# Two-layer cross-attention and mixture-of-experts kernel: the layer-1 combine re-ordered, and the residual rows kept in SBUF

## The chip, the core and the metric

The kernel runs on one core of a Trainium2 chip. The metric is the device time of one execution in microseconds (us). The engines have the profile's names: PE (TensorE matmul; PEld its weight loads), DVE (VectorE), ACT (ScalarE), POOL (GpSimd), SP (SyncE, which only issues DMAs here).

## The reference, cut to what matters

Two layers, each an attention block and a mixture of experts (MoE), on `x` of 64 x 64 x 256 (batch, channels, positions). LayerNorm is over the last axis, 256 wide.

```python
x = x + L0_xattn(layernorm(x), ctx, ...)     # 8 heads of 8 channels, rotary, output projection
x = x + L0_ffn(layernorm(x), ...)            # 64 experts, 8 chosen per token: comb = sum(one_hot * top_w)
x = x + L1_xattn(layernorm(x), ctx, ...)     # the same without rotary and output projection
x = x + L1_ffn(layernorm(x), ...)            # 64 experts, 8 per token, a capacity of 128 per expert
```

A token is one of the 4096 rows (batch, channel) of 256 values. The result of the first MoE for a token is the sum of eight expert rows, each times its weight, plus the row that went into the block.

## The kernel before

The program has four phases: attention of layer 0, experts of layer 0, attention of layer 1, experts of layer 1. An attention phase handles 32 pairs of batches; a pair is a tile of 128 rows x 256. It is a software pipeline. `LAG` gives each stage its delay in steps (load 0, comb 1, front 2, stack 3, smax 4, attn 5, back 6, route 7, place 8, post 9), so that step `s0` does each stage for another pair; there are 32 + 9 steps, and stage `attn` is on from step 5.

Within a step every engine has its own program, written out by hand in 16 units `u` (0 to 15). Unit `u` begins with one score product and one transposed score product on PE, one maximum on DVE (`red`, L1024) and one exponential on ACT (L832). The remaining small instructions are hung behind a chosen unit with `if u == ...`. An engine runs its program in order, so an instruction that waits holds all behind it. PE may be three maxima ahead of DVE (three `psS` banks) and two exponentials ahead of ACT (two `psE` banks). GpSimd has no units; its order is that of `body`, and `PACE` says after which exponential each of its eight indirect DMAs goes out.

What the change touches, in layer 1:
- **combine** (stage comb): GpSimd gathers eight expert rows per token into `yg` one step ahead (L712, offsets in `posb`, which DVE copies out of `row_all` at u 0, L1066). ACT multiplies them by their weights into `ys` (L838, units 1 to 8; `COMB` is the first). DVE sums them in four instructions at units 10 to 13 (`SUM` = 10): 4 rows with 4 (L1117), 2 with 2 (L1120), plus the residual `xin` (L1125), the last two (L1130), which gives `x2`. Its statistics follow at u 14 (L1203).
- **front**: GpSimd makes 1/sqrt(variance) (L725 to L730), ACT normalises `x2` to `xn` (u 6, L874), PE projects it, ACT writes `qk` and its first bf16 part (u 11, L898). GpSimd subtracts to get `rem` (L750), ACT rounds that to the second part (u 13, L907, waits for `rem`), GpSimd subtracts again for the third (L757). These two subtractions are "GpSimd's parts". On GpSimd they stand behind all eight gathers.
- **the residual**: `x2` is stored to `x2_d` in DRAM and loaded again as `xres` four steps later, where `x1` is formed (L1090). In layer 0 `x` itself is loaded twice, as `xin` and as `xres` (L1175).
- **routing**: `posi`, `rank` (L1095, L1096), `xr` weights (L1150), `rankf` (L1102), and the list of tokens `id_acc` (L1182 to L1186, which also steps `tok0`).

In layer 0 the eight indirect DMAs are scatters with offsets `posi` (L1113), which DVE writes beside the same values in `row_all` (L1114).

Of the kernel before, what the change touches and what calls it, by code (L numbers as in the profile page):

```python
# [31 lines left out]
P = 128  # L32
# [47 lines left out]
PACE = ((0, 2, 4, 6, 8, 10, 12, 14), (1, 2, 3, 5, 6, 7, 9, 10))  # L80

COMB = 1
SUM = 10
# [11 lines left out]
class Step:  # L95
# [8 lines left out]
    def buf(self, stage):  # L104
        return (self.s0 - LAG[stage]) % NB

# [53 lines left out]
def build(nc, x, ctx, tables, wts, out):  # L160
    stack = ExitStack()
    with stack:
# [15 lines left out]
        x2_d = dram("x2_d", (TOKENS, T))  # L178
# [24 lines left out]
        tok0 = sb("tok0", [P, 1])  # L203
# [45 lines left out]
        x2 = [ab(f"x2_{b}", [P, T]) for b in range(NB)]  # L249
        ctx_t = [ab(f"ctx{b}", [P, T]) for b in range(NB)]  # L250
        xres = [ab(f"xres{b}", [P, T]) for b in range(NB)]
# [40 lines left out]
        posb = [ab(f"posb{b}", [P, K], I32) for b in range(NB)]  # L292
# [40 lines left out]
        d_x, d_ctx, d_xres = sems("d_x"), sems("d_ctx"), sems("d_xres")  # L333
        d_parts, d_stack = sems("d_parts"), sems("d_stack")
        d_max = [sems("d_maxa"), sems("d_maxb")]
        d_x2, d_x1, d_xn, d_sent = sems("d_x2"), sems("d_x1"), sems("d_xn"), sems("d_sent")
# [21 lines left out]
        s_posb, s_match = sem("s_posb"), sem("s_match")  # L358
# [174 lines left out]
        def _(sp):  # L533
# [36 lines left out]
            def body(st):  # L570
# [6 lines left out]
                if st.on("attn"):  # L577

                    b, t = st.buf("attn"), st.pair("attn")
# [51 lines left out]
                if st.on("comb") and L == 1:  # L631
                    b, t = st.buf("comb"), st.pair("comb")
                    hold(sp, s_x2, st.n1("comb"))
                    sp.dma_start(x2_d[row(t), :], x2[b][:, :]).then_inc(d_x2[b], 16)
# [23 lines left out]
        def _(pool):  # L658
# [22 lines left out]
            def body(st):  # L681
# [8 lines left out]
                def scatter(k, unit):  # L690
                    if not st.on("post"):
                        return
                    b = st.buf("post")
                    if k == 0:
                        hold(pool, s_posi, st.n1("post"))
                        if st.s0 == LAG["post"] + PAIRS - 1:
                            pool.wait_ge(d_zero, 16 * CLEARS)
                    else:
                        paced(unit)
                    g.indirect_dma_start(xs_d[:, :], bass.IndirectOffsetOnAxis(posi[b][:, k:k + 1], 0),  # L700
                                         xr[b][:, 0:T], None).then_inc(d_sent[b], 16)

                def gather(k, unit):
                    if not st.on("load"):
                        return
                    b = st.buf("load")
# [5 lines left out]
                    g.indirect_dma_start(yg[:, k, :], None, y0_d[:, :],  # L712
                                         bass.IndirectOffsetOnAxis(posb[b][:, k:k + 1], 0)).then_inc(d_yg, 16)

                def moved(k, unit):
                    (scatter, gather)[L](k, unit)
# [14 lines left out]
                moved(0, PACE[L][0])  # L731
                for k in (1, 2, 3):
                    moved(k, PACE[L][k])
                if st.on("front"):
                    b = st.buf("front")
                    if L == 0:
# [3 lines left out]
                for k in (4, 5) if L == 0 else (4, 5, 6, 7):  # L740
                    moved(k, PACE[L][k])
                if st.on("front"):
# [4 lines left out]
                    if L == 1:  # L747
                        hold(pool, s_qr, st.n("front"))
                    hold(pool, s_p3, last(st, "front"))
                    g.tensor_tensor(rem[:, :, :], qk[b][:, :, :], parts[b][:, :, 0, :], ALU.subtract).then_inc(s_rem, 1)  # L750
                if L == 0:
                    moved(6, PACE[L][6])
                if st.on("front"):
                    b = st.buf("front")
                    hold(pool, s_p2, st.n("front"))
                    hold(pool, s_rem, st.n("front"))
                    g.tensor_tensor(parts[b][:, :, 2, :], rem[:, :, :], parts[b][:, :, 1, :], ALU.subtract).then_inc(s_p3, 1)  # L757
                if L == 0:
                    moved(7, PACE[L][7])
# [37 lines left out]
        def _(act):  # L797
# [5 lines left out]
            def body(st):  # L803
# [18 lines left out]
                for u in range(UNITS):  # L822
# [10 lines left out]
                    if L == 1 and COMB <= u < COMB + K and st.on("comb"):  # L833
# [11 lines left out]
                    if L == 1 and u == 3 and st.on("post"):  # L845
# [25 lines left out]
                    if u == 6 and st.on("front"):  # L871
                        b = st.buf("front")
                        wait(act, s_qp, last(st, "front", back=NB))
                        a.activation(xn[b][:, :], (xin, x2)[L][b][:, :], ACT.Identity, bias=rstd[:, 1, 0:1],  # L874
                                     scale=rstd[:, 0, 0:1]).then_inc(s_xn, 1)
                    if u == 6 and st.on("route"):
# [66 lines left out]
        def _(dve):  # L943
# [43 lines left out]
            v_.memset(tok0[:, :], 0.0)  # L987
# [29 lines left out]
            def body(st):  # L1017
# [43 lines left out]
                for u in range(UNITS):  # L1061
                    if st.on("smax"):
                        red(u)
                    if u == 0 and L == 1 and st.on("load"):
                        hold(dve, d_yg, st.n1("load", 16 * K, 0) - 32 * K)
                        v_.tensor_copy(posb[st.buf("load")][:, :], row_all[:, row(st.pair("load"), K)])\  # L1066
                          .then_inc(s_posb, 1)
# [17 lines left out]
                    if L == 1 and u == 8 and st.on("back"):  # L1085
                        b = st.buf("back")
                        dve.wait_ge(s_ntp, st.n("back"))
                        dve.wait_ge(d_xres[b], st.nbuf("back"))
                        wait(dve, d_x1[b], lastbuf(st, "back"))
                        v_.scalar_tensor_tensor(x1[b][:, :], psM[item_bank(1, "NT")][:, 0:T], bias[:, 8:9],  # L1090
                                                xres[b][:, :], ALU.add, ALU.add).then_inc(s_x1, 1)
                    if u == 9 and st.on("place") and L == 1:
# [5 lines left out]
                    if u == 10 and st.on("smax"):  # L1098
                        split_max("smax", 0)
                    if u == 10 and st.on("place") and L == 1:  # L1100
# [8 lines left out]
                    if u == 8 and st.on("place") and L == 0:  # L1109
                        b = st.buf("place")  # L1110
                        dve.wait_ge(s_chosen, st.n1("place"))
                        hold(dve, d_sent[b], st.nbuf1("place", 16 * K) - 16 * K)
                        v_.tensor_scalar(posi[b][:, :], chosen[b][:, :], -CHOSEN, None, ALU.add).then_inc(s_posi, 1)  # L1113
                        v_.tensor_scalar(row_all[:, row(st.pair("place"), K)], chosen[b][:, :], -CHOSEN, None, ALU.add)  # L1114
                    if L == 1 and u == SUM and st.on("comb"):
                        dve.wait_ge(s_comb, st.n1("comb", K))
# [4 lines left out]
                    if L == 1 and u == SUM + 2 and st.on("comb"):  # L1121
                        b = st.buf("comb")
                        ch.join("two")
                        dve.wait_ge(d_x[b], st.nbuf("comb"))
                        ch.add(v_.tensor_tensor(ys[:, 0, :], ys[:, 0, :], xin[b][:, :], ALU.add), "one")  # L1125
                    if L == 1 and u == SUM + 3 and st.on("comb"):
                        b = st.buf("comb")
                        ch.join("one")
                        wait(dve, d_x2[b], st.nbuf1("comb") - 16)
                        v_.tensor_tensor(x2[b][:, :], ys[:, 0, :], ys[:, 1, :], ALU.add).then_inc(s_x2, 1)  # L1130
# [12 lines left out]
                    if u == 9 and st.on("place"):  # L1143
# [26 lines left out]
                    if L == 0 and u == 12 and st.on("back"):  # L1170
                        b = st.buf("back")
                        dve.wait_ge(s_wo, st.n("back"))
                        dve.wait_ge(d_xres[b], st.nbuf("back"))
                        wait(dve, d_x1[b], lastbuf(st, "back"))
                        v_.scalar_tensor_tensor(x1[b][:, :], psM[item_bank(0, "WO")][:, 0:T], bias[:, 4:5], xres[b][:, :],  # L1175
                                                ALU.add, ALU.add).then_inc(s_x1, 1)
                    if L == 1 and u == 13 and st.on("post"):
# [3 lines left out]
                        ch.join()  # L1181
                        ch.add(v_.scalar_tensor_tensor(id_acc[:, :], ps[:, 0:E], tok0[:, 0:1], id_acc[:, :],  # L1182
                                                       ALU.mult, ALU.add))
                        ch.join()
                        ch.add(v_.tensor_scalar(tok0[:, :], tok0[:, :], float(P), None, ALU.add))
                        v_.tensor_tensor(id_acc[:, :], ps[:, E:2 * E], id_acc[:, :], ALU.add).then_inc(s_list, 1)  # L1186
                        dve.wait_ge(s_list, st.n1("post"))
                    if u == 13 - 2 * L and st.on("back"):
# [8 lines left out]
                    if u == (9, 14)[L] and st.on("comb"):  # L1197
# [5 lines left out]
                        ch.add(v_.bn_stats(stats[:, 0, :], (xin, x2)[L][b][:, :]), "stats0")  # L1203
# [413 lines left out]
```

## Time and profile before

| what | value |
|---|---|
| median of 3 runs | 2235.93 us (2235.29 to 2240.8) |
| the profiled execution's own time | 2231.69 us |
| its span, first to last instruction | 2229.9 us |
| busy, share of the span | PE 77%, DVE 67%, ACT 59%, PEld 51%, POOL 44% |
| mean granted TensorE clock | 0.933 of full |

The span is what the profile covers; 1.8 us lie around it. A share over the whole span is a mean over four phases with different limits, so the phases are read apart: attention of layer 0 ends near 680 us, experts of layer 0 near 1170 us, attention of layer 1 near 1987 us.

### The profile page before, as it was taken

The numbers are of one execution on the slowest core, as the hardware profiler recorded it, in microseconds if no ns is written. First come the engines' busy times: TensorE is split into PE (matmuls) and PEld (weight loads), VectorE is DVE, ScalarE is ACT, GpSimd is POOL, SyncE is SP. The second block draws the span as 40 slices with busy tenths as digits, with TensorE's granted clock in tenths as the row PEclk, the third lists the DMA queues.
The fourth block names the chain that finished last, engine by engine and source line by source line (L and its number), as shares of the span: only waits on it lengthen the run. The fifth ranks groups of instructions, "written<-read, shape, count | busy, mean of one in ns | idle before, by whom it ended". The sixth has DMA issues, their size and how long they took to land. (4 is left out here: it accounts for less than half of the span.)

```text
span 2229.9 us, 45225 instructions
## 1 busy us (share of the span) xinstructions
PE 1711.6 (77%) x12724; PEld 1132.3 (51%) x12879; DVE 1487.9 (67%) x4525; ACT 1315.4 (59%) x3396; POOL 990.1 (44%) x1114
## 2 busy tenths in 40 slices
PE   4998898989855999999990677777777777856551
PEld 2555555555434788888880334334444344535441
DVE  5888888888852455555333788888898888953331
ACT  1776776667642566666662677777777777741120
POOL 4266666666662000000006655555554554137883
PEclk9999999999986999999995899999999999977996
DMA  5678777777627966666654767666566566348856
GB/s 143 157 210 224 212 196 199 198 193 198 179 94 218 320 196 202 197 196 199 197 176 126 183 162 188 173 173 167 140 167 164 143 169 143 101 118 194 187 100 110
DMA packets 413090, 390.99 MB, mean 175 GB/s; under 512 B 46641, under 2 KB 385073, under 8 KB 412849
## 3 DMA queue, kind: packets, MB, share of 16 engines
q1 hardware_dynamic: 341888, 259.97, 43.9%
q0 software_dynamic: 37904, 90.22, 16.1%
q10 hardware_dynamic: 33056, 37.90, 5.8%
q8 instruction: 113, 1.85, 0.4%
q14 instruction: 129, 1.05, 0.2%
HBM read 233.74 MB, written 170.16 MB: 181 GB/s over the span
## 5 line engine op out<-in xcount | busy, mean ns | idle before, releaser
L832 ACT ACTIVATE prob<-psE 128x512 f32<-128x512 f32 x1024 | 604.8, 599 | 327.6 <-PE psE L1405 274.6
L1024 DVE TENSOR_REDUCE mx<-psS 128x2 f32<-128x512 f32 x1024 | 687.0, 677 | 143.8 <-PE psS L1394 85.8
L712 POOL DMA_INDIRECT yg<-y_d,posb x256 | 272.4, 1064 | 704.0 <-DVE posb L1066 489.3
L1405 PE MATMUL psE<-q,k 128*128 128x256 bf16 x2048 | 400.3, 278 | 52.3 <-ACT prob L832 30.1
L1394 PE MATMUL psS<-k,q 128*128 128x512 bf16 x869 | 339.0, 392 | 91.5 <-DVE mx L1024 67.9
L1510 PE MATMUL psE<-wt,xgT 128*128 (+1 forms) x1536 | 328.5, 338 | 1.4 <-ACT xgT L924 1.3
L1346 DVE TENSOR_TENSOR hid<-sil,psE 128x96 f32<-128x96 f32 x384 | 97.8, 255 | 340.2 <-ACT sil L929 316.1
L700 POOL DMA_INDIRECT xs_d<-xr,posi x256 | 251.3, 982 | 128.2 <-ACT prob L832 80.3
L1405 PEld LDWEIGHTS psE<-q,k 128*128 128x128 bf16 x2048 | 186.4, 99 | 208.4 <-ACT prob L832 65.6
L1421 PE MATMUL psO<-prob,v 128*32 128x256 f32 x4096 | 286.7, 399 | 1.7 <-ACT osb L813 1.7
L924 ACT COPY xgT<-psS 128x256 f32<-128x256 f32 x384 | 144.8, 377 | 206.1 <-PE psS L1504 147.9
L1510 PEld LDWEIGHTS psE<-wt,xgT 128*128 128x128 f32 x1536 | 249.7, 196 | 7.4 <-issue 5.2
L1504 PE MATMUL psS<-ident,xg 128*128 128x128 f32 x768 | 155.2, 284 | 111.9 <-DMA xg<-xn_d,idx 72.9
L1522 PE MATMUL psM<-wt,hT 96*128 (+1 forms) x768 | 234.9, 388 | 0.0
L1394 PEld LDWEIGHTS psS<-k,q 128*128 128x128 bf16 x1024 | 103.9, 102 | 233.4 <-DVE mx L1024 105.9
L1504 PEld LDWEIGHTS psS<-ident,xg 128*128 128x128 f32 x768 | 104.8, 144 | 173.4 <-DMA xg<-xn_d,idx 81.0
L933 ACT COPY y_all<-psM 128x256 f32<-128x256 f32 x320 | 119.1, 372 | 86.5 <-PE psM L1522 85.6
L1421 PEld LDWEIGHTS psO<-prob,v 128*32 128x32 f32 x4096 | 110.0, 112 | 103.1 <-issue 54.6
L929 ACT ACTIVATE sil<-psE 128x96 f32<-128x96 f32 x384 | 96.3, 251 | 92.2 <-PE psE L1510 84.1
L838 ACT ACTIVATE ys<-yg,w_all 128x256 f32<-128x256 f32 x256 | 126.8, 502 | 27.6 <-DMA yg<-y_d,posb 27.6
L1522 PEld LDWEIGHTS psM<-wt,hT 96*128 96x128 f32 x768 | 119.2, 196 | 15.6 <-issue 0.4
L1436 PE MATMUL psM<-xn,proj_q 128*128 128x256 f32 x128 | 47.1, 452 | 87.0 <-ACT xn L874 79.0
(218 smaller groups left out, 2714.9 us busy)
## 6 DMA issues: line engine op xcount, KB each, us to landing
xg<-xs_d SPq DMA_DIRECT2D x320, 128.0 KB, 2.6
y_d<-y_all SPq DMA_DIRECT2D x320, 128.0 KB, 2.3
q<-q_stack_d SPq DMA_DIRECT2D x128, 256.0 KB
k<-k_stack_d SPq DMA_DIRECT2D x128, 256.0 KB
wt<-in_gu ACTq DMA_DIRECT2D x128, 192.0 KB
q_stack_d<-parts SPq DMA_DIRECT2D x64, 192.0 KB
k_stack_d<-parts SPq DMA_DIRECT2D x64, 192.0 KB
wt<-in_dn ACTq DMA_DIRECT2D x128, 96.0 KB
```

The lines of the kernel that those rows point to most:

```text
L700: g.indirect_dma_start(xs_d[:, :], bass.IndirectOffsetOnAxis(posi[b][:, k:k + 1], 0), xr[b][:, 0:T], None).then_inc(d_sent[b], 16)
L712: g.indirect_dma_start(yg[:, k, :], None, y0_d[:, :], bass.IndirectOffsetOnAxis(posb[b][:, k:k + 1], 0)).then_inc(d_yg, 16)
L832: a.activation(prob[gr][:, u % 4, :], psE[ring][:, :], ACT.Exp, scale=SCALE).then_inc(s_exp, 1)
L838: a.mul(ys[:, k, :], yg[:, k, :], w_all[:, bass.ds(st.pair("comb") * K + k, 1)]).then_inc(s_comb, 1)
L924: a.copy(xgT[st.buf("X", 2)][:, :, :].rearrange("p c t -> p (c t)"), psS[st.buf("X", 2)][:, 0:2 * P]).then_inc(s_xgT, 1)
L1024: v_.tensor_reduce(mx[b][:, bg // 4, :].rearrange("p (h r) -> p h r", h=2)[:, :, (bg % 4) * 2 + tt], psS[(UNITS * (st.s0 - LAG["smax"]) + ...
L1394: m_.matmul(psS[(UNITS * (st.s0 - LAG["smax"]) + u) % 3][:, :], q2[b][:, bg, tt * P:(tt + 1) * P], k2[b][:, bg, :], start=True, stop=True) ...
L1405: ins = m_.matmul(psE[ring][:, i * T:(i + 1) * T], k2[b][:, bg, hh * T + i * P:hh * T + (i + 1) * P], q2[b][:, bg, :], start=True, stop=True)
L1421: ins = m_.matmul(psO[32 * j:32 * j + 32, (q % 2) * T:(q % 2 + 1) * T], v[b][:, i, 4 * q + j, :], prob[gr][:, j, i * T:(i + 1) * T], start ...
L1504: ins = m_.transpose(psS[i][:, c * P:(c + 1) * P], xg[b][:, c * P:(c + 1) * P], ident[:, :])
L1510: ins = m_.matmul(psE[i][:, 0:2 * I], xgT[i][:, c, :], weights_of(st, "GU", table, P, 2 * I * c, 2 * I), start=(c == 0), stop=(c == 1))
L1522: m_.matmul(psM[i][:, 0:T], hT[i][:, :], weights_of(st, "D", table, I, 4 * I, T), start=True, stop=True).then_inc(s_yp, 1)
```

## The change

In short:
- `KEEP = 8` buffers `x2` hold the residual rows from where they are made (layer 0: loaded; layer 1: summed) to where `x1` is formed. `x2_d`, `xres`, their DMAs and their waits go.
- Layer 1's combine: one of the eight products and the residual become one DVE instruction at u 5, `ys[7] = yg[7] * w + xin`; ACT makes seven products, at units 0 to 6; the three sums left stand at units 9, 10, 11; the statistics of `x2` at u 12.
- GpSimd in layer 1: with `attn` on, the gathers, then the parts, and the first part now also waits for `x2` of the same step (`s_x2`). With `attn` off (steps 2 to 4 among them) the parts stand ahead of the gathers.
- The offsets of scatters and gathers are read from `row_all`; `posb` goes, and `posi` in layer 0; `tok0` becomes a constant.
- `rank` and the `xr` weights move from u 9 to u 12, `rankf` from 10 to 13, the `hote` product on ACT from 3 to 10, `xr` on ACT from 6 to 8, statistics of `x1` from 11 to 12; in layer 0 `w_all` from 9 to 8.

```diff
-PACE = ((0, 2, 4, 6, 8, 10, 12, 14), (1, 2, 3, 5, 6, 7, 9, 10))
-COMB = 1
-SUM = 10
+KEEP = 8
+PACE = ((0, 2, 4, 6, 8, 10, 12, 14), (1, 2, 3, 4, 5, 6, 7, 9))
+COMB = 0
+SUM = 9
...
+    def kept(self, stage):
+        return (self.s0 - LAG[stage]) % KEEP
...
                 hold(sp, s_xn, last(st, "load", back=NB))
-                sp.dma_start(xin[b][:, :], (x, x1_d)[st.L][row(t), :]).then_inc(d_x[b], 16)
+                if st.L == 0:
+                    hold(sp, s_x1, last(st, "load", back=KEEP))
+                    sp.dma_start(x2[st.kept("load")][:, :], x[row(t), :]).then_inc(d_x[b], 16)
+                else:
+                    sp.dma_start(xin[b][:, :], x1_d[row(t), :]).then_inc(d_x[b], 16)
...
-                    hold(sp, s_x1, last(st, "attn", back=NB))
-                    if L == 1:
-                        hold(sp, d_x2[b], st.nbuf1("attn"))
-                    sp.dma_start(xres[b][:, :], (x, x2_d)[L][row(t), :]).then_inc(d_xres[b], 16)
...
-                    hold(sp, s_x2, st.n1("comb"))
-                    sp.dma_start(x2_d[row(t), :], x2[b][:, :]).then_inc(d_x2[b], 16)
...
-                    if k == 0:
-                        hold(pool, s_posb, st.n1("load"))
-                    if st.s0 > LAG["load"]:
-                        hold(pool, s_comb, st.n1("load", K, k + 1 - K))
+                    if k < K - 1:
+                        wait(pool, s_comb, st.n1("load", K - 1, k + 2 - K))
+                    else:
+                        wait(pool, s_sum, st.n1("load", 1, 0))
                     paced(unit)
...
+                def remainder():
...
+                        hold(pool, s_qr, st.n("front"))
+                        if st.on("comb") and st.on("attn"):
+                            pool.wait_ge(s_x2, st.n1("comb"))
                     hold(pool, s_p1, st.n("front"))
                     hold(pool, s_p3, last(st, "front"))
                     g.tensor_tensor(rem[:, :, :], qk[b][:, :, :], parts[b][:, :, 0, :], ALU.subtract).then_inc(s_rem, 1)
...
+                elif st.on("attn"):
+                    for k in range(K):
+                        gather(k, PACE[L][k])
+                    remainder()
+                    third_part()
+                else:
+                    remainder()
+                    third_part()
+                    for k in range(K):
+                        gather(k, PACE[L][k])
...
-                        hold(dve, d_sent[b], st.nbuf1("place", 16 * K) - 16 * K)
-                        v_.tensor_scalar(posi[b][:, :], chosen[b][:, :], -CHOSEN, None, ALU.add).then_inc(s_posi, 1)
-                        v_.tensor_scalar(row_all[:, row(st.pair("place"), K)], chosen[b][:, :], -CHOSEN, None, ALU.add)
+                        v_.tensor_scalar(row_all[:, row(st.pair("place"), K)], chosen[b][:, :], -CHOSEN, None, ALU.add)\
+                          .then_inc(s_posi, 1)
+                    if L == 1 and u == 5 and st.on("comb"):
+                        b, t = st.buf("comb"), st.pair("comb")
+                        dve.wait_ge(d_yg, st.n1("comb", 16 * K))
+                        dve.wait_ge(d_x[b], st.nbuf("comb"))
+                        wait(dve, s_x2, st.n1("comb", 1, 0))
+                        v_.scalar_tensor_tensor(ys[:, K - 1, :], yg[:, K - 1, :], w_all[:, t * K + K - 1:t * K + K],
+                                                xin[b][:, :], ALU.mult, ALU.add).then_inc(s_sum, 1)
...
-                    if L == 1 and u == SUM + 2 and st.on("comb"):
...
-                        ch.add(v_.tensor_tensor(ys[:, 0, :], ys[:, 0, :], xin[b][:, :], ALU.add), "one")
-                    if L == 1 and u == SUM + 3 and st.on("comb"):
...
-                        v_.tensor_tensor(x2[b][:, :], ys[:, 0, :], ys[:, 1, :], ALU.add).then_inc(s_x2, 1)
...
+                        v_.tensor_tensor(x2[st.kept("comb")][:, :], ys[:, 0, :], ys[:, 1, :], ALU.add).then_inc(s_x2, 1)
```

## Rows read from the trace of the kernel before

**Rows 1.** windows: length, busy PE, PEld, DVE, ACT, POOL; clock, DMA share, GB/s
```profile
38.00:608.00 570.00, 511.46 (x4288) 297.60 (x4361) 476.89 (x1377) 390.12 (x921) 353.31 (x421) 1.00 0.74 197
1172.00:1244.00 72.00, 13.12 (x35) 6.03 (x37) 31.72 (x56) 22.03 (x50) 51.78 (x58) 0.55 0.58 151
1244.00:1896.00 652.00, 487.49 (x3979) 259.69 (x4046) 561.80 (x1397) 483.68 (x1133) 334.78 (x385) 0.94 0.65 163
```

**Rows 2.** waits by total, 1244 to 1896 us: us in total, times, longest
```profile
PEld psS L1394 <- DVE mx L1024: 78.9, 63, 2.1
...
DVE mx L1024 <- PE psS L1394: 35.9, 27, 4.8
ACT parts L907 <- POOL rem L750: 34.5, 21, 1.8
```

**Rows 3.** VectorE in order of time, one layer-1 step: start us, duration us
```profile
1666.34 0.69 DVE L1024 TENSOR_REDUCE mx<-psS 128x2 f32<-128x512 f32 x1
1666.94 0.16 DVE L1066 COPY posb<-row_all 128x8 int32<-128x8 int32 x1
1667.01 0.69 DVE L1024 TENSOR_REDUCE mx<-psS 128x2 f32<-128x512 f32 x1
...
1677.37 0.69 DVE L1024 TENSOR_REDUCE mx<-psS 128x2 f32<-128x512 f32 x1 [1.82 <-issue]
...
1683.40 1.51 DVE L1125 TENSOR_TENSOR ys<-ys,xin 128x256 f32<-128x256 f32 x1
1684.83 0.68 DVE L1024 TENSOR_REDUCE mx<-psS 128x2 f32<-128x512 f32 x1
1685.43 1.35 DVE L1130 TENSOR_TENSOR x<-ys 128x256 f32<-128x256 f32 x1
1686.70 0.27 DVE L1182 SCALAR_TENSOR_TENSOR id_acc<-psM,tok,id_acc 128x64 f32<-128x64 f32 x1
...
1689.63 0.69 DVE L1024 TENSOR_REDUCE mx<-psS 128x2 f32<-128x512 f32 x1
```

**Rows 4.** GpSimd in order of time, the same step
```profile
1683.45 1.17 POOL L750 TENSOR_TENSOR rem<-qk,parts 128x512 f32<-128x512 f32 x1
1685.35 1.15 POOL L757 TENSOR_TENSOR parts<-rem,parts 128x512 bf16<-128x512 f32 x1 [0.73 <-ACT parts L907]
```

**Rows 5.** ScalarE in order of time, the same step
```profile
1670.37 0.60 ACT L832 ACTIVATE prob<-psE 128x512 f32<-128x512 f32 x1 [0.23 <-PE psE L1405]
...
1684.65 0.62 ACT L907 CAST parts<-rem 128x512 bf16<-128x512 f32 x1 [1.71 <-POOL rem L750]
```

**Rows 6.** tile ys, 1262 to 1900 us: ns min/median/max, first, last start
```profile
L1130 DVE TENSOR_TENSOR x<-ys x28: 407/1347/1351, 1263.1 to 1897.9; 128x256 f32<-128x256 f32 x28
```

**Rows 7.** VectorE in order of time, a step without combine
```profile
1901.17 1.28 DVE L1024 TENSOR_REDUCE mx<-psS 128x2 f32<-128x512 f32 x2
...
1918.41 0.69 DVE L1024 TENSOR_REDUCE mx<-psS 128x2 f32<-128x512 f32 x1
```

**Rows 8.** one line's instructions, L1113 of layer 0: ns min/median/max
```profile
L1113 DVE TENSOR_SCALAR posi<-chosen x32: 161/325/540, 111.8 to 658.5; 128x8 int32<-128x8 f32 x32
```

**Rows 9.** GpSimd in order of time, steps 2 and 3 of layer 1
```profile
1208.28 0.95 POOL L712 DMA_INDIRECT yg<-y_d,posb  x1 [0.30 <-issue]
1209.25 1.16 POOL L750 TENSOR_TENSOR rem<-qk,parts 128x512 f32<-128x512 f32 x1
1211.14 1.15 POOL L757 TENSOR_TENSOR parts<-rem,parts 128x512 bf16<-128x512 f32 x1 [0.73 <-ACT parts L907]
...
1225.17 1.17 POOL L750 TENSOR_TENSOR rem<-qk,parts 128x512 f32<-128x512 f32 x1
```

**Rows 10.** ScalarE in order of time, step 3 of layer 1
```profile
1211.09 2.10 ACT L838 ACTIVATE ys<-yg,w_all 128x256 f32<-128x256 f32 x5
...
1214.04 0.60 ACT L874 ACTIVATE xn<-x,rstd 128x256 f32<-128x256 f32 x1
...
1216.72 0.60 ACT L898 CAST parts<-qk 128x512 bf16<-128x512 f32 x1
```

More of the change, by code:

```diff
@@ L248, in build @@
         xin = [ab(f"xin{b}", [P, T]) for b in range(NB)]
-        x2 = [ab(f"x2_{b}", [P, T]) for b in range(NB)]
+        x2 = [ab(f"x2_{b}", [P, T]) for b in range(KEEP)]
         ctx_t = [ab(f"ctx{b}", [P, T]) for b in range(NB)]
-        xres = [ab(f"xres{b}", [P, T]) for b in range(NB)]
         xn = [ab(f"xn{b}", [P, T]) for b in range(NB)]
@@ L699, in scatter @@
                         paced(unit)
-                    g.indirect_dma_start(xs_d[:, :], bass.IndirectOffsetOnAxis(posi[b][:, k:k + 1], 0),
+                    g.indirect_dma_start(xs_d[:, :], bass.IndirectOffsetOnAxis(row_all[:, row(st.pair("post") * K + k, 1)], 0),
                                          xr[b][:, 0:T], None).then_inc(d_sent[b], 16)
@@ L705, in gather @@
                         return
-                    b = st.buf("load")
-                    if k == 0:
-                        hold(pool, s_posb, st.n1("load"))
-                    if st.s0 > LAG["load"]:
-                        hold(pool, s_comb, st.n1("load", K, k + 1 - K))
+                    if k < K - 1:
+                        wait(pool, s_comb, st.n1("load", K - 1, k + 2 - K))
+                    else:
+                        wait(pool, s_sum, st.n1("load", 1, 0))
                     paced(unit)
                     g.indirect_dma_start(yg[:, k, :], None, y0_d[:, :],
-                                         bass.IndirectOffsetOnAxis(posb[b][:, k:k + 1], 0)).then_inc(d_yg, 16)
-                def moved(k, unit):
-                    (scatter, gather)[L](k, unit)
+                                         bass.IndirectOffsetOnAxis(row_all[:, row(st.pair("load") * K + k, 1)], 0)).then_inc(d_yg, 16)
                 if st.on("front") or st.on("route"):
@@ L730, in body, with rotated @@
                     g.tensor_tensor(rstd[:, 1, :], below[:, :], rstd[:, 0, :], ALU.mult).then_inc(s_rstd, 1)
[L731 to L736, printed above, removed]
+                def rotated():
+                    if L == 0 and st.on("front"):
+                        b = st.buf("front")
                         hold(pool, s_qr, st.n("front"))
@@ L739, in body @@
                         g.tensor_tensor(qk[b][:, :, :], rope[:, 0, :, :], rope[:, 1, :, :], ALU.add).then_inc(s_qk, 1)
-                for k in (4, 5) if L == 0 else (4, 5, 6, 7):
-                    moved(k, PACE[L][k])
-                if st.on("front"):
+                def remainder():
+                    if not st.on("front"):
+                        return
                     b = st.buf("front")
@@ L873, in body @@
                         wait(act, s_qp, last(st, "front", back=NB))
-                        a.activation(xn[b][:, :], (xin, x2)[L][b][:, :], ACT.Identity, bias=rstd[:, 1, 0:1],
+                        a.activation(xn[b][:, :], x2[st.kept("front")][:, :], ACT.Identity, bias=rstd[:, 1, 0:1],
                                      scale=rstd[:, 0, 0:1]).then_inc(s_xn, 1)
-                    if u == 6 and st.on("route"):
+                    if u == (6, 8)[L] and st.on("route"):
                         b = st.buf("route")
@@ L1063, in body @@
                         red(u)
[L1064 to L1067, printed above, removed]
                     if u == 0 and L == 1 and st.s0 == 0:
@@ L1087, in body @@
                         dve.wait_ge(s_ntp, st.n("back"))
-                        dve.wait_ge(d_xres[b], st.nbuf("back"))
                         wait(dve, d_x1[b], lastbuf(st, "back"))
                         v_.scalar_tensor_tensor(x1[b][:, :], psM[item_bank(1, "NT")][:, 0:T], bias[:, 8:9],
-                                                xres[b][:, :], ALU.add, ALU.add).then_inc(s_x1, 1)
-                    if u == 9 and st.on("place") and L == 1:
+                                                x2[st.kept("back")][:, :], ALU.add, ALU.add).then_inc(s_x1, 1)
+                    if u == 12 and st.on("place") and L == 1:
                         b = st.buf("place")
@@ L1142, in body @@
                         ch.add(v_.reciprocal(den[:, 1:2], den[:, 0:1]), "inv")
-                    if u == 9 and st.on("place"):
+                    if u == (8, 12)[L] and st.on("place"):
                         b = st.buf("place")
@@ L1180, in body @@
                         dve.wait_ge(s_lsp, st.n1("post"))
[L1181 to L1185, printed above, removed]
+                        wait(dve, s_list, st.n1("post", 1, 0))
+                        ch.add(v_.scalar_tensor_tensor(id_acc[:, :], ps[:, 0:E], float(P * st.pair("post")), id_acc[:, :],
+                                                       ALU.mult, ALU.add), "ids")
+                        ch.join("ids")
                         v_.tensor_tensor(id_acc[:, :], ps[:, E:2 * E], id_acc[:, :], ALU.add).then_inc(s_list, 1)
-                        dve.wait_ge(s_list, st.n1("post"))
-                    if u == 13 - 2 * L and st.on("back"):
+                    if u == 13 - L and st.on("back"):
                         b = st.buf("back")
```

59 lines of the change are left out of this document (27 added, 32 removed).

## The prediction, made before the change was run

> **What bounds the kernel now.** I read the phases first, since the four have different limits, and then the stretch that the change is about. In the attention of layer 0 PE is busy 511.5 of 570 us, 90% [rows 1]. In the steady part of layer 1's attention, 1244 to 1896 us, DVE leads with 561.8 of 652 us (86%), PE has 75%, ACT 74%, POOL 51% [rows 1]. The stretch before it, 1172 to 1244 us, is the pipeline filling: POOL is busy 51.8 of 72 us and PE 13 [rows 1]. The change works on these last two, so there the sum is made.
>
> Then the waits: in the steady part PE's weight loads wait 78.9 us for DVE's maxima, DVE waits 35.9 us for PE, ACT waits 34.5 us, in 21 pieces, for GpSimd's `rem` [rows 2]. So DVE holds the others up more than they hold it, and once a step ACT stands for `rem`.
>
> Then one step in order of time. It starts at 1666.34 and the next at 1689.63, 23.29 us [rows 3]. Up to the maximum of unit 8 at 1677.37 there are 11.03 us, with DVE idle 1.82 us at their end: I call this part A. From there to 1689.63 DVE has no idle time: part B, 12.26 us [rows 3]. In B two additions of 128x256 take 1.51 and 1.35 us [rows 3], where the shortest of their kind takes 0.41 [rows 6]. GpSimd's `rem` starts 0.05 us behind the first and ends at 1684.62, its third part starts 0.08 us ahead of the second and ends at 1686.50 [rows 3, 4]: both additions last until about 0.27 us after GpSimd's instruction. They stand still while it runs.
>
> **The sums (steady steps).** Taken from start to next start, since instructions overlap.
> - The residual's addition leaves B: 1684.83 - 1683.40 = 1.43 us [rows 3].
> - The last addition no longer meets GpSimd, as `rem` now waits for its result. It holds DVE 1686.70 - 1685.43 = 1.27 us now and some 0.35 us when free (0.41 less the overlap of 0.06 seen behind each maximum): -0.92 [rows 3, 6].
> - `tok0` and `posb`: 0.07 us each (posb is 1667.01 - 1666.94) [rows 3]: -0.14, half of it in B.
> - The product with the residual at u 5 is new: about 0.4 us, an estimate from the free addition [rows 6] of the same size. It lies in A, where DVE's 1.82 us of idle time covers it [rows 3]. Without that cover it costs 0.4. ACT's eighth product goes.
> - New collisions. `rem` begins right behind `x2`, at DVE's u 11. A maximum (0.60) later DVE is at `rank` and the `xr` weights, moved to u 12. `posi` of layer 0, 8 elements from SBUF to SBUF, is such an instruction: 0.325 us in the median against 0.161 at least [rows 8], because GpSimd's rotary addition ends beside it. With `rem` 1.16 us long, `rank` is stopped from 0.6 us after `x2` to about 1.2, so 0.53 us. The third part starts 0.73 us behind `rem` [rows 4] and lasts 1.15; DVE's `rankf`, moved to u 13, reaches it about 0.3 us before its end: 0.33. Together +0.86. Bounds: nothing, if integer instructions of 8 and 16 elements pass, and 2.3, the whole of both parts. I take 0.86, what the order of the instructions gives.
> - Part A keeps its length but for `posb`: it hangs on the chain exponential 4, product, `v`, `qk`, `xn`, PE's projection and values, maximum 8. `hote`'s departure from u 3 gives nothing, as exponential 4 waits for PE anyway, 0.23 us [rows 5]. The ACT instructions moved to u 8 and u 10 (about 1.2 us) lie in B, where ACT stands 1.71 us for `rem` [rows 5]; after the change that wait is nearly gone. Bounds: 0 and -0.6 (one product and `hote` fewer on the chain).
>
> The Trainium skill, "SBUF — State Buffer", section "Who interferes with whom", states that a DVE copy, cast or tensor_scalar can take the port pair shared with GpSimd, that an instruction with two SBUF inputs collides with a GpSimd instruction that reads SBUF, and that whoever comes second waits for the whole instruction. By that rule the 0.86 us stands; the trace agrees for two-input additions (1.51 against 0.41) and for one tensor_scalar, and no row shows an integer one or the cast. If these pass, the sum is 24 us lower.
>
> Per step: 1.43 + 0.92 + 0.14 - 0.86 = 1.63 us. PE's clock averages 0.94 in this stretch [rows 1], a loss of 12% of the time at the lower level, seen behind PE's waits for DVE; shorter waits should give back a little, and I take 0.15 us. That is 1.8 us in each of the 28 steps with everything on (x28, starts 1263.1 to 1897.9, mean 23.5) [rows 6]: **-50 us**. A check that DVE's work is what counts: a step without combine lasts 1918.41 - 1901.17 = 17.24 us [rows 7].
>
> **The filling of the pipeline.** With `attn` off the parts now come ahead of the gathers. Steps 2 to 4 have a front and no `attn`. Before, a step there lasts 1225.17 - 1209.25 = 15.92 us, and GpSimd goes from gathers to `rem` without a gap [rows 9]; the chain to the first part (products at 1211.09, `xn` at 1214.04, first part from 1216.72 to 1217.32) ran beside the gathers [rows 10]. After, it is in series: last gather to first product 1.9 (1208.28 + 0.95 to 1211.09), products to first part 6.2, `rem` to third part's end 3.0 (1209.25 to 1212.29), eight gathers at 0.95 + 0.30 each 10.0 [rows 9, 10]: 21.1 us. The next step's products need these gathers landed, and the next gathers stand behind parts that need these products. So +5.2 in each of three steps, and something for the third step's slower landing beside the stack loads: **+17 us**, between 15 and 20. Nothing hides it, since POOL is the phase's bound.
>
> **Layer 0** is PE's: `posi` gone leaves `row_all` to be stopped in its place, `xres` and its 128 KB go from SP and the DMA queues, which nothing waits for. 0, within 3 us. `x2_d`'s store and load in layer 1 go from SP; SP's wait for `s_x2` held the stack's writes, which now go out about 2 us earlier, into slack. GpSimd's wait for `s_x2` has behind it `rem`, the third part, and the next step's reciprocal roots, which have slack as well; ACT's u 13 waits for `rem`, about 0.3 us by my order of events instead of 1.71.
>
> **Sum:** 2231.69 - 50 + 17 = 2198.7 against the profiled execution; the runs' median stands 4.2 us above it, so 2203.
>
> **Rivals.**
> - *More is gained.* The integer instructions are not stopped (+0.86 back) and ACT's lighter units shorten A by 0.3: 2.8 us a step, 78 - 17 = 61, so about 2175. For it: `rank` has no trace of its own against a GpSimd instruction; the step without combine is 6 us shorter [rows 7]. Against: the stopped `posi` [rows 8].
> - *The steady gain is small.* With DVE shorter, PE's and ACT's own chain sets B too; a step loses 1.0 instead of 1.8: 28 - 17, about 2225.
> - *Slower.* One mechanism: the parts stand ahead of the gathers while the pipeline fills, +17 us once, and the steps give back less than 0.6 us each, since both parts stop DVE for all of their 2.3 us wherever they lie. 2.49 - 2.3 = 0.2 a step, 5 us: 2248. For it: both parts now follow `x2` and DVE is at small SBUF instructions there. Against: maxima and statistics, which read one operand, fill most of DVE's time behind `x2`. It decides at 17/28 = 0.6 us a step.
> - *Nothing changes:* the two effects cancel within 0.3% (6.7 us, what a measurement of this kernel can tell from no change).
>
> **Chances.** Forecast (2190 to 2215) 0.42; more is gained (2160 to 2190) 0.26; small gain (2215 to 2229) 0.13; nothing 0.08; slower 0.11. The range 2168 to 2232 leaves out the tail of the first rival and most of the last. Faster 0.81, same 0.08, slower 0.11.
>
> **What the profile after should show.** L1130's last addition at 0.4 us; the new product at u 5 at about 0.45; `rank` (now at u 12) near 0.7 instead of 0.16; ACT's wait for `rem` under 0.5 us; steps of 21.7 us; `rem` of steps 2, 3, 4 about 21 us apart instead of 16; layer 0 unchanged. The forecast is wrong if the filling costs far from 17 us, or if ACT or PE takes DVE's place in B, which would show as DVE idle there.

## The result, and the profile after

The changed kernel takes **2254.57 us** (median of 11 runs, 2246.22 to 2260.21), the kernel before on the same chips 2238.3 (11 runs, 2231.88 to 2246.52): ratio 1.007, 95% interval 1.0051 to 1.009, so 0.7% slower. The forecast was 2203 with a range of 2168 to 2232. The profiled execution took 2255.57 us, its span is 2253.8 (before 2229.9).

VectorE's maxima of unit 0 mark the steps, and two marks divide the difference of the spans, 23.9 us. The third step with maxima in layer 1 starts at 1266.0 in the kernel before and at 1287.6 after: +21.6, the filling. The 28 steps from there (before they end at 1918.41 [rows 7]) take 652.4 us and 654.9: +2.5, where -50 was forecast. What follows takes 311.5 us and 311.3. Every A, B and step length given as a mean below is over these 28 steps.

The stretches of the kernel after: length, busy PE, PEld, DVE, ACT, POOL; clock, DMA share, GB/s.

```profile
38.00:608.00 570.00, 509.32 (x4284) 298.14 (x4358) 474.39 (x1345) 390.00 (x920) 352.84 (x419) 1.00 0.71 189
1172.00:1256.00 84.00, 13.93 (x31) 6.31 (x32) 27.16 (x43) 20.67 (x46) 40.95 (x48) 0.52 0.41 104
1256.00:1920.00 664.00, 491.88 (x3983) 262.74 (x4052) 526.28 (x1352) 468.13 (x1103) 319.81 (x392) 0.93 0.62 151
```

Layer 0 is as it was [rows 1]. In the steady part DVE has 35 us less work (561.8 before), and the stretch is no shorter. Its waits (us in total, times, longest), 1256 to 1920 us:

```profile
DVE mx L1033 <- PE psS L1396: 68.3, 30, 4.5
PEld psM L1438 <- ACT xn L884: 56.7, 22, 3.9
PEld psS L1396 <- DVE mx L1033: 50.0, 88, 1.5
...
DVE rec L1047 <- remote: 43.9, 24, 3.7
...
ACT prob L842 <- remote: 34.3, 14, 3.3
...
ACT parts L917 <- POOL rem L740: 17.0, 25, 1.3
```

Before, DVE waited 35.9 us for PE's scores and PE's weights 78.9 us for DVE; now it is 68.3 and 50.0, and ACT's wait for `rem` has halved, from 34.5 [rows 2]. Two waits on something that the trace can't name ("remote") have grown most, those of DVE's reciprocals and of ACT's exponentials. In the kernel before, 1244 to 1896 us, they were few:

```profile
DVE rec L1038 <- remote: 7.7, 3, 3.4
...
ACT prob L832 <- remote: 6.9, 4, 3.7
```

The program says what a reciprocal waits for: the semaphore of PE's transposition and nothing else. One step of VectorE in the kernel after shows where the waits lie (start us, duration us):

```profile
1598.91 1.28 DVE L1033 TENSOR_REDUCE mx<-psS 128x2 f32<-128x512 f32 x2
...
1605.36 0.47 DVE L1121 SCALAR_TENSOR_TENSOR ys<-yg,w_all,xin 128x256 f32<-128x256 f32 x1
...
1605.89 0.24 DVE L1047 RECIPROCAL rec<-psM 128x16 f32<-128x16 f32 x1
...
1608.10 0.26 DVE L1047 RECIPROCAL rec<-psM 128x16 f32<-128x16 f32 x1 [1.18 <-remote]
...
1612.22 0.69 DVE L1033 TENSOR_REDUCE mx<-psS 128x2 f32<-128x512 f32 x1 [3.12 <-PE psS L1396]
...
1617.07 0.40 DVE L1135 TENSOR_TENSOR x<-ys 128x256 f32<-128x256 f32 x1
...
1618.00 0.79 DVE L1099 TENSOR_SCALAR rank<-posi 128x8 int32<-128x8 int32 x1
...
1620.19 0.49 DVE L1104 CAST rankf<-rank 128x16 bf16<-128x16 int32 x1
...
1622.94 1.28 DVE L1033 TENSOR_REDUCE mx<-psS 128x2 f32<-128x512 f32 x2
```

Part B, 1612.22 to 1622.94, is 10.72 us instead of 12.26 [rows 3], as forecast. Part A, 1598.91 to 1612.22, is 13.31 instead of 11.03, with DVE idle 3.12 us at its end and 1.18 in its middle. GpSimd in the same step:

```profile
1600.72 1.07 POOL L705 DMA_INDIRECT yg<-y_d,row_all  x1 [0.50 <-ACT ys L848]
1602.11 0.97 POOL L705 DMA_INDIRECT yg<-y_d,row_all  x1 [0.31 <-ACT ys L848]
1603.38 0.95 POOL L705 DMA_INDIRECT yg<-y_d,row_all  x1 [0.30 <-issue]
1604.63 0.96 POOL L705 DMA_INDIRECT yg<-y_d,row_all  x1 [0.30 <-issue]
1605.89 0.95 POOL L705 DMA_INDIRECT yg<-y_d,row_all  x1 [0.30 <-issue]
1608.68 0.94 POOL L705 DMA_INDIRECT yg<-y_d,row_all  x1 [1.83 <-ACT ys L848]
...
1617.61 1.15 POOL L740 TENSOR_TENSOR rem<-qk,parts 128x512 f32<-128x512 f32 x1 [1.42 <-DVE x L1135]
```

and PE, then ACT:

```profile
1605.53 0.63 PE L1436 MATMUL psM<-ident,osb 128*128 128x128 f32 x4 [0.20 <-issue]
1606.21 0.38 PE L1407 MATMUL psE<-q,k 128*128 128x256 bf16 x2
1608.86 0.91 PE L1438 MATMUL psM<-xn,proj_q 128*128 128x256 f32 x2 [2.27 <-ACT xn L884]
1609.71 1.94 PE L1423 MATMUL psO<-prob,v 128*32 128x256 f32 x16
```
```profile
1607.33 0.60 ACT L842 ACTIVATE prob<-psE 128x512 f32<-128x512 f32 x1 [1.94 <-PE psE L1407]
...
1608.22 0.59 ACT L884 ACTIVATE xn<-x,rstd 128x256 f32<-128x256 f32 x1
```

PE's transposition ends at 1606.16 (the profile models the ends of matmuls), the reciprocal that reads it starts at 1608.10, and DVE was free from 1606.93: PE's result is seen 1.94 us late, behind five gathers that start 1.25 to 1.4 us apart. Exponential 6 of ACT waits through the same time, `xn` follows it, PE stands 2.27 us for `xn`, and its clock is then granted at 0.56 (1608.8 to 1612.2; 1.2 GHz is 0.5), so that the 16 matmuls of the values take 1.94 us (1.07 in the same step of pace_before below). Maximum 8 hangs on all that.

The filling: GpSimd's `rem` of steps 2, 3 and 4, and ACT's first products of a step:

```profile
1200.62 1.15 POOL L740 TENSOR_TENSOR rem<-qk,parts 128x512 f32<-128x512 f32 x1 [6.50 <-ACT qk L853]
...
1212.71 0.95 POOL L705 DMA_INDIRECT yg<-y_d,row_all  x1 [0.30 <-issue]
...
1226.30 1.15 POOL L740 TENSOR_TENSOR rem<-qk,parts 128x512 f32<-128x512 f32 x1 [10.95 <-ACT qk L853]
...
1252.48 1.89 POOL L740 TENSOR_TENSOR rem<-qk,parts 128x512 f32<-128x512 f32 x1 [11.44 <-issue]
```
```profile
1219.98 2.50 ACT L848 ACTIVATE ys<-yg,w_all 128x256 f32<-128x256 f32 x6 [17.56 <-DMA yg<-y_d,row_all]
```

25.7 and 26.2 us apart, where it was 15.9 [rows 9] and the forecast said 21.1. The last gather ends at 1213.66 and the first product starts at 1219.98: 6.3 us, where 1.9 was taken. Beside these gathers SyncE sends the writes and loads of the stacks, from 1203.67 to 1212.39; beside the gathers of [rows 9] it sent only one store and one load of `x`.

### The profile page after: what moved, and what is told of

Its sections match the earlier page's. It is cut to its first block and busy times, and to the rows that moved or that the text cites. A ratio compares the mean times of both kernels' runs of the same rounds, so it can differ in the third digit from the quotient of the medians.

```text
span 2253.8 us, 44954 instructions
## 1 busy us (share of the span) xinstructions
PE 1714.0 (76%) x12724; PEld 1135.3 (50%) x12879; DVE 1446.2 (64%) x4428; ACT 1298.6 (58%) x3364; POOL 965.6 (43%) x1114
## 5 line engine op out<-in xcount | busy, mean ns | idle before, releaser
L705 POOL DMA_INDIRECT yg<-y_d,row_all x256 | 249.2, 974 | 712.9 <-SPq L376 485.4
L694 POOL DMA_INDIRECT xs_d<-xr,row_all x256 | 251.2, 981 | 128.8 <-ACT prob L842 82.9
L1438 PE MATMUL psM<-xn,proj_q 128*128 128x256 f32 x128 | 52.4, 496 | 160.1 <-ACT xn L884 150.0
L848 ACT ACTIVATE ys<-yg,w_all 128x256 f32<-128x256 f32 x224 | 110.1, 500 | 67.1 <-DMA yg<-y_d,row_all 67.1
L1524 PEld LDWEIGHTS psM<-wt,hT 96*128 96x128 f32 x768 | 118.2, 194 | 15.3 <-DVE hT L1353 0.5
```

What stands on the lines that cost most here:

```text
L694: g.indirect_dma_start(xs_d[:, :], bass.IndirectOffsetOnAxis(row_all[:, row(st.pair("post") * K + k, 1)], 0), xr[b][:, 0:T], None).then_in ...
L705: g.indirect_dma_start(yg[:, k, :], None, y0_d[:, :], bass.IndirectOffsetOnAxis(row_all[:, row(st.pair("load") * K + k, 1)], 0)).then_inc( ...
L1524: m_.matmul(psM[i][:, 0:T], hT[i][:, :], weights_of(st, "D", table, I, 4 * I, T), start=True, stop=True).then_inc(s_yp, 1)
```

## The experiments

All were timed against the kernel before on the same chip. The chips differ between the rows (the kernel before has medians of 2229.5 to 2238.3 us on them), so two rows are compared by their ratios. A and B are means over the 28 steps, in us; "fill" is the start of the first of them; the clock is that of the execution.

```
                        median us  ratio    95%            fill    A      B      step   clock
before                  2238.3     1                       1266.0  11.38  11.92  23.30  0.933
after                   2254.57    1.007    1.0051-1.009   1287.6  12.87  10.52  23.39  0.924
fill_order              2211.82    0.9895   0.9852-0.9938  1260.2  12.42  10.57  22.99  0.936
pace_before             2202.02    0.9873   0.9826-0.9919  1285.1  11.11  10.52  21.63  0.937
stack_later             2226.48    0.9985   0.9958-1.0012  1283.9  11.77  10.58  22.36  0.933
rank_back               2237.64    1.0019   1.0-1.0038     1288.6  13.20   9.72  22.92  0.924
before_dense            2275.77    1.0201   1.0158-1.0244  1266.3  12.91  11.87  24.78  0.925
half_rows               2235.39    1.0009   0.9984-1.0035  1281.1  11.96  10.50  22.46  0.939
eighth_rows             2226.22    0.9994   0.9973-1.0014  1273.7  12.11  10.54  22.65  0.929
three_back              2152.43    0.9649   0.9608-0.9689  1255.5  11.23   9.59  20.82  0.945
gathers_in_b            2238.99    1.0031   1.0011-1.0051  1259.3  12.09  11.67  23.76  0.925
three_back_spread       2150.36    0.9649   0.9632-0.9665  1253.0  10.51  10.34  20.85  0.945
three_back_stack_later  2150.22    0.9656   0.9634-0.9679  1253.9  11.02   9.61  20.63  0.948
```

**fill_order**: the kernel after, gathers ahead of the parts in all steps of layer 1.

```diff
-                elif st.on("attn"):
+                else:
                     for k in range(K):
                         gather(k, PACE[L][k])
                     remainder()
                     third_part()
-                else:
-                    remainder()
-                    third_part()
-                    for k in range(K):
-                        gather(k, PACE[L][k])
```

> The changed kernel with the gathers ahead of the two parts in every step of layer 1, so also while the pipeline fills; nothing else differs. Theory 'the fill costs': the fill's three steps go back from 26 us to 16 us each and the first exponential of layer 1 comes some 12 us earlier, its first product some 22 us earlier; the time is 18 to 26 us under the changed kernel, near 2230. Rival 'the steady steps alone cost': less than 5 us, because the steady steps absorb it.

Measured: the first theory holds, and the effect is larger than it said. The fill mark is back at 1260.2, 27.4 us earlier than after and 5.8 earlier than before. One us of the 27.4 is an earlier first gather (1168.51 for 1169.52). So the order of the parts cost more than the 17 us of the forecast. The steady steps, which this edit doesn't touch, were also 0.4 us shorter in this execution; that part of the gain isn't explained.

**pace_before**: the kernel after, with the old pace of the gathers.

```diff
-PACE = ((0, 2, 4, 6, 8, 10, 12, 14), (1, 2, 3, 4, 5, 6, 7, 9))
+PACE = ((0, 2, 4, 6, 8, 10, 12, 14), (1, 2, 3, 5, 6, 7, 9, 10))
```

> The changed kernel with the gathers of layer 1 paced as before the change, (1, 2, 3, 5, 6, 7, 9, 10) in place of (1, 2, 3, 4, 5, 6, 7, 9). Theory 'burst': while gathers are in flight back to back TensorE's results reach the other engines late, and the chain of units 5 to 8 waits for that; with the gaps back, part A (maximum 0 to maximum 8) falls from 13.3 us towards 11.3, 1 to 2 us in each of 27 steps, 25 to 50 us in all. Rival 'the product at unit 5 or the earlier stack loads lengthen part A': no change, within 5 us.

Measured: the largest single effect, 23.39 to 21.63 us a step, or 2.0% by the ratios. The rival falls, as this kernel keeps both the product at unit 5 and the earlier stack loads. The same step as above, VectorE:

```profile
1571.97 1.28 DVE L1033 TENSOR_REDUCE mx<-psS 128x2 f32<-128x512 f32 x2
...
1578.94 0.24 DVE L1047 RECIPROCAL rec<-psM 128x16 f32<-128x16 f32 x1
...
1579.90 0.24 DVE L1047 RECIPROCAL rec<-psM 128x16 f32<-128x16 f32 x1
...
1582.78 0.69 DVE L1033 TENSOR_REDUCE mx<-psS 128x2 f32<-128x512 f32 x1 [1.90 <-PE psS L1396]
```

The second reciprocal comes 0.96 us behind the first instead of 2.21, and A is 10.81. The "remote" waits of DVE's reciprocals are gone from the waits; ACT's wait for `rem` is 4.1 us in total. What differs ahead of it is a pause of GpSimd between its third gather (1576.43) and its fourth (1578.43), 1.06 us of idle time for 0.30; PE and SyncE's loads of the stacks keep their places in the step.

**before_dense**: the other side, the kernel before with only the dense pace `(1, 2, 3, 4, 5, 6, 7, 9)`.

> The kernel before with one thing changed: its gathers of layer 1 behind exponentials 1, 2, 3, 4, 5, 6, 7, 9 instead of 1, 2, 3, 5, 6, 7, 9, 10. Theory of the dense gathers: part A (maximum 0 to maximum 8 of a step) goes from 11.4 to about 12.9 us on the mean, as between the two paces of the kernel after (11.1 and 12.9), part B stays at 11.9, and 28 steps make it some 30 to 50 us slower than the kernel before. Rival, that the dense pace only hurts a step whose part B was shortened (DVE then has no slack): less than 10 us slower. Second rival: the earlier gathers bring rem forward and shorten ACT's wait for it, so it gets faster by up to 10 us.

Measured: 2.0% slower, A 12.91 and B 11.87, as the theory of the dense gathers says; its rivals fall. Waits of 1245 to 1938 us:

```profile
DVE mx L1024 <- PE psS L1394: 61.3, 29, 4.5
PEld psM L1436 <- ACT xn L874: 57.2, 22, 4.1
...
DVE rec L1038 <- remote: 42.8, 20, 2.9
ACT prob L832 <- remote: 37.2, 17, 3.5
...
ACT parts L907 <- POOL rem L750: 5.1, 13, 0.6
```

They are the waits of the kernel after, without any other part of the change. The pace even does what it looks good for, ACT's wait for `rem` falls from 34.5 us [rows 2] to 5.1, and still loses 1.5 us a step.

**stack_later**: the kernel after; SyncE loads the stacks only behind the exponentials 0 to 7.

```diff
                     b = st.buf("stack")
+                    if L == 1 and st.on("attn"):
+                        sp.wait_ge(s_exp, st.n("attn", UNITS, 8))
```

> The changed kernel with one wait more on SyncE: in layer 1 the loads of the stack into q2 and k2 go out only when the eighth exponential of the step is done, some 10 us into the step instead of 4. Theory 'burst' (of gathers alone): part A stays at 13.3 us within 0.5, the time within 8 us. Rival 'the earlier stack loads meet the gathers and hold TensorE up': part A falls to about 11.3 us, 30 to 50 us in all.

Measured: A 12.87 to 11.77, between the two expectations and nearer to the rival's 11.3. The reciprocals' "remote" waits fall from 43.9 to 16.4 us. With the loads out of part A the same dense gathers do less harm, so it takes both to make the whole of it.

**rank_back**: the kernel after; `rank` and the `xr` weights back at unit 9, `rankf` at unit 10 (`u == 12` to `u == 9`, `u == 13` to `u == 10`, `(8, 12)[L]` to `(8, 9)[L]`).

> The changed kernel with rank and the xr weights back at unit 9 and rankf back at unit 10. Theory 'port': rank and rankf take 0.16 us again instead of 0.79 and 0.48; part B (maximum 8 to the next maximum 0) falls from 10.7 to about 9.9 us, some 0.85 us in each of 25 steps, 20 us in all. Rival 'part B is set by TensorE and ScalarE': the two instructions are short again, but the step keeps its length.

Measured: B is 0.80 us shorter, close to the 0.86 of the forecast. The two instructions after, and in rank_back (ns min/median/max):

```profile
L1099 DVE TENSOR_SCALAR rank<-posi x32: 153/786/793, 1354.4 to 2005.0; 128x8 int32<-128x8 int32 x32
...
L1104 DVE CAST rankf<-rank x32: 156/483/487, 1356.6 to 2005.3; 128x16 bf16<-128x16 int32 x32
```
```profile
L1099 DVE TENSOR_SCALAR rank<-posi x32: 151/160/193, 1350.5 to 1992.6; 128x8 int32<-128x8 int32 x32
...
L1104 DVE CAST rankf<-rank x32: 158/164/414, 1352.5 to 1992.9; 128x16 bf16<-128x16 int32 x32
```

So the theory of the port holds and its rival falls. Part A gave 0.33 us of it back, which is why the gain, 0.47 us a step, fell short of 20 us.

**half_rows** and **eighth_rows**: the kernel after, each gather with a half and an eighth of its bytes (half_rows shown; a view of the same tensor with narrower rows). The products read the piece that came two and eight times over, so the rest of the expert output is left out and the result is another one; only the times are used.

```diff
-                    g.indirect_dma_start(yg[:, k, :], None, y0_d[:, :],
+                    y0 = y0_d[:, :]
+                    g.indirect_dma_start(yg[:, k, 0:T // 2], None,
+                                         bass.AP(y0.tensor, y0.offset, [[T // 2, 2 * TILES0 * P], [1, T // 2]]),
```

> The kernel after, but each gather fetches 512 B instead of 1 KB for each of its 128 rows (the same number of descriptors at the same pace, half the bytes); the products read the half row twice, so half of the expert output that layer 1's residual takes is left out. If PE's results come late because of the bytes that the gathers move: part A falls from 12.9 towards 11.1 us, some 25 to 50 us faster than the kernel after. If it is the making of the descriptors or their number: part A stays at 12.5 to 13.2, within 10 us of the kernel after.

> As half_rows, but each gather fetches 128 B for each of its 128 rows (an eighth; same number of descriptors, same dense pace). half_rows took part A from 12.87 to 11.96 us on the mean. If the bytes of the gathers make PE's results late, the rest goes too: A at 10.2 to 11.2, steps of about 21.5 us, some 50 us faster than the kernel after. If the other half is the number of descriptors or their making on GpSimd: A stays near 12.0, as half_rows, about 2235 us.

Measured: half the bytes take 0.9 us of A, an eighth no more (12.11). Waits of half_rows (1250 to 1890 us), then of eighth_rows (1245 to 1885):

```profile
DVE rec L1049 <- remote: 53.7, 26, 3.7
...
ACT prob L844 <- remote: 30.8, 14, 4.2
```
```profile
DVE rec L1049 <- remote: 53.3, 25, 3.7
...
ACT prob L844 <- remote: 29.5, 13, 4.1
```

The late reciprocals and exponentials are all there with an eighth of the bytes. So for the most part it is not what the gathers carry that delays PE's results, but something that each gather has whatever its size; neither expectation of one cause alone held. The bytes do count in the filling, where the landing is waited for: the mark is 6.5 and 13.9 us earlier, of which 2.2 and 6.8 are an earlier first gather (1167.33 and 1162.74), so 4.3 and 7.1 us.

**three_back**: the kernel after with fill_order, pace_before and rank_back together. What is left of the change is the sums, `x2`'s eight buffers, the direct residual and the smaller moves.

> The kernel after with three things as the kernel before had them: gathers ahead of the parts in every step of layer 1, the old pace of the gathers, and rank, rankf and the xr weights at units 9 and 10. If the three effects add (27 us from the filling of the pipeline, 1.76 us a step from the pace, 0.5 to 0.8 us a step from rank outside GpSimd's parts): steady steps of about 20.9 us and 2255 - 27 - 49 - 18 = 2161 us, between 2150 and 2175. If rank at unit 9 gives back in part A what it saves in part B, as it did with the dense pace (A +0.33, B -0.80): steps of 21.3 and about 2170 to 2180.

Measured: 2152.43 us, **3.5% faster than the kernel before**. The three effects add, and with the old pace `rank` no longer gives back in A (11.23 against 11.11) what it saves in B (9.59 against 10.52). Its steady part, 1250 to 1838 us:

```profile
1250.00:1838.00 588.00, 487.23 (x4155) 253.86 (x4148) 509.49 (x1394) 470.77 (x1113) 327.03 (x380) 0.99 0.69 168
```

The clock is 0.99 where it was 0.94 [rows 1], and PE's weight loads wait 28.4 us for DVE's maxima where it was 78.9 [rows 2]: with shorter waits of PE fewer falls to the lower level.

**gathers_in_b**, **three_back_spread** and **three_back_stack_later** start from three_back: gathers behind exponentials 1, 2, 3, 9, 9, 10, 10, 11; behind 1, 2, 4, 5, 7, 8, 9, 10; and with stack_later's wait.

> The kernel of three_back with its last five gathers of a step put behind exponentials 9, 9, 10, 10, 11, so that nothing but three gathers lies in part A. Theory of the dense gathers: part A loses what is left of late PE results, 10.2 to 10.6 us instead of 10.8 to 11.1; in part B the burst of five meets PE's exponentials and DVE's maxima, where the waits are short, and either DVE's queue covers it (steps 0.3 us shorter, 10 us faster than three_back) or rem, now behind exponential 11, comes late for ACT's u 13 and B grows by 1 to 3 us (30 to 80 us slower). If a burst costs wherever it lies, the second.

> three_back with its gathers behind exponentials 1, 2, 4, 5, 7, 8, 9, 10 (never more than two close together before unit 6; one more pause, none more in part B). If what counts is the number of gathers back to back: part A 10.3 to 10.8 instead of 11.2, about 2140. If it is which link of the chain a gather meets (exponentials 6 and 7, the reciprocals, xn, the values): the gather moved to exponential 7 meets it, and A is 11.2 to 12.5, up to 30 us slower than three_back.

> three_back with SyncE's loads of the stacks held until exponential 7 of the step, as in stack_later, which took A from 12.87 to 11.77 us with the dense pace. If the loads and the gathers add up in what makes PE late: A 10.4 to 10.8 instead of 11.2, about 2135 to 2145. If the old pace alone already frees the chain: within 5 us of three_back.

Measured: gathers_in_b loses 87 us against three_back. B grows by 2.1 us, as the second expectation had it, and A too, by 0.9, where at least 0.6 less was expected; why A grows is open. Its waits, 1238 to 1902 us:

```profile
DVE mx L1028 <- PE psS L1391: 103.3, 111, 3.7
...
ACT parts L912 <- POOL rem L740: 62.6, 27, 5.0
```

`rem` is late (15.3 us in three_back), which is 1.7 us a step, but DVE's 111 short waits for PE (38 in three_back, 68.2 us) point to harm of the burst's own in B as well. three_back_spread shows it cleaner: 10.51 in A, as expected, and 0.75 more in B, where its last three gathers (1.25 us apart) now lie. In one of its steps a maximum then waits 0.93 us for PE's scores and an exponential 1.90, where the step of three_back looked at has no such waits; the time is the same. three_back_stack_later gains 0.2 us a step in its profiled execution and 2 us in the median, within what the measurement can tell: with the old pace the loads of the stacks do next to no harm.

## Why the prediction was wrong

The step that failed is **"Part A keeps its length but for `posb`"**, with bounds 0 and -0.6. The change of `PACE` stood in the diff and had no term: the gathers were taken as work of GpSimd, which has slack, and of the DMA queues. A grew by 1.49 us on the mean, and the two kernels that differ in the pace alone put 1.76 us (after) and 1.48 (before) on it: 28 x 1.76 = 49 us, as much as the steady steps were to give back. Of the 56.9 us between the 2198.7 of the sum and the profiled 2255.57, 52.5 lie in the 28 steps and 4.6 in the filling. With the old pace the 28 steps take 605.6 us, 46.7 less than before, where -50 was forecast.

- *The sums, the last addition.* Right. L1135 takes 0.40 us (forecast 0.41), and `x2` meets nothing. By the terms that lie in B it should be 1.56 us shorter: it is 1.54 in the step shown, 1.40 on the mean. The first two steps of the stretch gain 2.2, the last two 0.8 and -0.65.
- *The product at u 5*: 0.47 us for 0.4, hidden; in pace_before A is no longer than before.
- *New collisions, +0.86.* Right: 0.79 and 0.49 us for about 0.69 and 0.49, and 0.80 came back with rank_back. By the rule of the Trainium skill, "SBUF — State Buffer", "Who interferes with whom", a tensor_scalar and a cast can be stopped as well, and the trace agrees for the integer ones (0.786 against 0.160 us, 0.483 against 0.164).
- *ACT's wait for `rem`.* Forecast under 0.5 us a step: 17.0 / 28 = 0.6 after, 0.15 with the old pace.
- *The clock*, -0.15 a step from shorter waits of PE: the waits grew and it went the other way, 0.93 for 0.94; with the old pace it is 0.97, with all three back 0.99. The sign of the link was right.
- *The filling*, +17: the mechanism was right, the size not. From the first gather of layer 1 to the fill mark it takes 93.2 us before, 118.1 after and 91.7 in fill_order, so the order costs 25 to 26 us. The mis-sized term is "last gather to first product 1.9", which is 6.3 and 5.8 us here. It was read from a step beside whose gathers SyncE moved next to nothing; with the parts ahead, the stacks' writes and loads lie beside every gather. In the kernel before, the first landing beside such traffic took 3.7 us (1225.15 to 1228.88), and in eighth_rows, with an eighth of the gathers' bytes, the two are 3.2 and 3.0. No run moved the stack traffic away from these gathers, so its share is argued. The longer landing makes a cycle of 26 us, not 21.1, and a step behind the three is late too (the second with maxima takes 28.4 us where it took 22.1). The first gather of layer 1 was issued 3.3 us earlier than before, which hides as much of it.
- *Layer 0*: 0, right.
- *SP's queue.* The loads of the stacks go out 4.0 us into the step shown, where it was 4.8 and 5.9 in two steps before: 1 to 2 us earlier, forecast 2. "Into slack" holds with the old pace (0.2 us a step), not with the dense one, where moving them out of part A gives 1.1. The earlier place itself can hardly account for more than 0.3 us a step: in before_dense, where they go out 4.6 us into a step, the dense pace costs 1.48 for 1.76.

Of the rivals "slower" came, with 2248 us near the measured time by luck, and not by its mechanism: GpSimd's parts stop DVE by 0.8 us a step and not by 2.3. A rival "the gathers come closer together and meet PE's and ACT's chain" was missing, though the trace of the kernel before shows the sign. In two steps near the start of the steady part the first five gathers follow each other as closely as in the kernel after (1268.34 to 1273.48 in one of them), and there the reciprocal waits 3.08 and 3.38 us on "remote", 6.5 of the 7.7 us in all.

## What to carry to other kernels

Price every moved DMA issue, also one that goes to an engine with slack: it isn't the issuing engine's time alone that a burst of gathers costs, but that of each link of a chain that runs beside it. When several edits go in together, the parts that shorten work and the parts that reorder it should be costed, and where possible run, each by itself; here the sums were worth 47 us, and two reorderings, of the pace and of the filling, hid all of it. And a pause between gathers that looks like waste may be what lets a chain through.

## What the runs showed of the hardware

While gathers of GpSimd follow each other at 1.25 to 1.4 us, TensorE's results reach ScalarE and VectorE late: the reciprocal that reads a transposition ended at 1606.16 starts at 1608.10, and the waits on it come to 43.9 us in 664, against none in 614 with a pause in the sequence. This holds with an eighth of the bytes (53.3 us), and is made worse by SyncE's loads of the stacks at the same time (A 12.87 against 11.77); with the pause these loads cost 0.2 us (11.23 against 11.02). Whether the descriptors, their writing by GpSimd or the gathers' own completions are in the way of PE's semaphores stays open: no run here took one of these away without the others.
